# Layer 1 of a two-layer recurrent block on eight cores: another order of its steps, another plan of PSUM banks, and other steps on GpSimd

### Which function is being tuned?

```python
q = elu(q) + 1; k = elu(k) + 1                    # 16 heads of 64
k = k / sum(k); q = q / sum(q)
denom_acc = cumsum(k, axis=2)
shifted = denom_acc one step back, 0 at the first
key_denom = sum(shifted * k), 1 at the first step
beta = sigmoid(beta) * key_denom
k = k / (key_denom + EPS)
denominator = sum(denom_acc * q)
# each step: v_old = W k; W += beta (v - v_old) k^T; out = W q
layer_out = SCALE * out / (denominator + EPS)
s = layer_norm(h + layer_out @ w_o.T, ln_g, ln_b)
# experts
p = top 2 of softmax(x @ Wr + br), scaled to sum 1
g = silu(sum over the chosen: p * (gelu(x @ W1 + b1) @ W2 + b2))
x = x + s * g
```

### Which lines change?

GpSimd makes all four feature products whole, and four small steps that sum the ranks of the experts; halving sums leave it. VectorE computes the coefficients from sums that are not normalised. The last expert's output, the layer norm and the gate are worked per sequence, with the layer norm formed ahead of the gate. ScalarE takes the first relu in two halves and copies the values of sequence 0 earlier. On TensorE the down product and attention output of sequence 1 stand ahead of the projections, and the head transposes and output products stand earlier among the expert tiles; the expert layer and the values use other banks. The core of the diff:

```diff
 FT = FF1 // P
 NF = EXPERTS * FT
 SMALL = HEADS + EXPERTS
-HEADS_AT = 13
+HEADS_AT = (8, 14)
+OUT_AT = (10, 16)
 POOL_HEADS = 10
-BIAS_AT = 7
+BIAS_AT = 10
 NB = 3 * HD + SMALL
 EPS = 1e-5
...
         GU_SLOTS = (YY, R0)
         QK_SLOTS = (R1, R0, HH, YY)
         X1T_SLOTS = (R0[:, 0:P], HH[:, 512:512 + P])
-        V_SLOTS = (R1, HH)
-        H = [R0[:, 0:512], R0[:, 512:1024]]
-        Y = (YY[:, 0:256], YY[:, 256:512], YY[:, 512:768], R0[:, 0:256])
+        V_SLOTS = (R1, R0)
+        H = [HH[:, 0:512], HH[:, 512:1024]]
+        Y = ((YY[:, 0:128], YY[:, 128:256]), (YY[:, 256:384], YY[:, 384:512]), (YY[:, 512:640], YY[:, 640:768]),
+             (R0[:, 0:128], R0[:, 512:640]))
...
             product(0, 0, 1)
-            halve(0)
-            halve_features(2)
-            halve_features(3)
             product(1, 1, 2)
-            halve(1)
+            product(2, 1, 3)
+            pool.wait_ge(compared, 2)
+            pool.wait_ge(const_ready, 6)
+            gp.tensor_tensor(eq[:, :, :, :], eq[:, :, :, :], lower[:, :, :].unsqueeze(1).broadcast_to([P, SEQS, EXPERTS, EXPERTS]),
+                             ALU.mult).then_inc(rank_step, 1)
+            pool.wait_ge(rank_step, 1)
+            gp.tensor_tensor(gt[:, :, :, :], gt[:, :, :, :], eq[:, :, :, :], ALU.add).then_inc(rank_step, 1)
+            pool.wait_ge(rank_step, 2)
+            gp.tensor_tensor(g2[:, :, :, :], gt[:, :, :, 0:2], gt[:, :, :, 2:4], ALU.add).then_inc(rank_step, 1)
+            pool.wait_ge(rank_step, 3)
+            gp.tensor_tensor(rank[:, :, :], g2[:, :, :, 0], g2[:, :, :, 1], ALU.add).then_inc(rank_ready, 1)
+            product(3, 2, 3)
...
-            pool.wait_ge(gate_ready, 1)
-            gp.tensor_tensor(gbias[:, :, :], gm[:, :, :], ROWS[:, D:2 * D].unsqueeze(1).broadcast_to([P, SEQS, D]), ALU.mult).then_inc(gbias_part, 1)
-            pool.wait_ge(gbias_part, 1)
-            gp.tensor_tensor(gbias[:, :, :], gbias[:, :, :], x1[:, :, :], ALU.add).then_inc(gbias_ready, 1)
             rstd_out(1)
...
@@ -467,9 +464,9 @@
             raised(q_h, sg[:, 1, :], slice(FF0, 2 * FF0), h_scaled, 2, h_abs)
             tanh_down(0)
             copy_pT1(1)
+            copy_at(1)
+            copy_hidden(1)
             copy_x1T(0)
-            copy_hidden(1)
-            copy_at(1)
             tanh_down(1)
@@ -478,10 +475,13 @@
                 sc.activation(EX[:, n, :], QK_SLOTS[n][:, :], ACT.Relu, scale=-1.0).then_inc(qk_relu, 1)
             def exp(n):
-                act.wait_ge(qk_relu, n + 1)
+                act.wait_ge(qk_relu, n + 2)
                 sc.activation(EX[:, n, :], EX[:, n, :], ACT.Exp, scale=-1.0).then_inc(qk_exp, 1)
-            relu(0)
+            act.wait_ge(q0_half, 1)
+            sc.activation(EX[:, 0, 0:512], QK_SLOTS[0][:, 0:512], ACT.Relu, scale=-1.0).then_inc(qk_relu, 1)
+            act.wait_ge(qk_done, 1)
+            sc.activation(EX[:, 0, 512:HD], QK_SLOTS[0][:, 512:HD], ACT.Relu, scale=-1.0).then_inc(qk_relu, 1)
             exp(0)
             copy_x1T(1)
...
@@ -509,21 +509,22 @@
                 if f >= 8:
                     act.wait_ge(mlp2_done, f // FT - 1)
                 sc.activation(HT_SLOTS[f % 8], H[f % 2][:, 0:2 * P], ACT.Gelu, bias=B1[:, f:f + 1]).then_inc(hT_ready, 1)
-                if f == FT:
+                if f == 1:
                     act.wait_ge(v_done, 1)
                     sc.activation(V0, V_SLOTS[0][:, :], ACT.Copy).then_inc(v0_copied, 1)
                 if f == BIAS_AT:
                     act.wait_ge(gwT_done, 1)
                     sc.activation(gwT[:, :, :], by_seq(YY[0:EXPERTS, 768:1024]), ACT.Copy).then_inc(gwT_copied, 1)
-                if f == BIAS_AT + 2:
+                if f == BIAS_AT + 1:
                     act.wait_ge(bias_done, 1)
                     sc.activation(mo[:, 1, :, :], by_seq(YY[:, 512:768]), ACT.Copy).then_inc(bias_copied, 1)
-                if f in (HEADS_AT, HEADS_AT + 1):
-                    copy_oT(0, f - HEADS_AT)
-            copy_oT(1, 0)
-            copy_oT(1, 1)
-            act.wait_ge(moe_summed, 1)
-            sc.activation(tm[:, :, :], mo[:, 1, :, :], ACT.Tanh).then_inc(moe_tanh, 1)
+                for t in range(SEQS):
+                    if f == HEADS_AT[t]:
+                        copy_oT(t, 0)
+                        copy_oT(t, 1)
+            for t in range(SEQS):
+                act.wait_ge(moe_summed, t + 1)
+                sc.activation(tm[:, t, :], mo[:, 1, t, :], ACT.Tanh).then_inc(moe_tanh, 1)
...
@@ -842,8 +831,9 @@
             features(0)
             s0 = sum_features(0)
             features(1)
+            s1 = sum_features(1)
+            need(s1)
+            kp = mark(v.tensor_tensor(pp[:, 0, :], fs[:, 0, :], fs[:, 1, :], ALU.mult))
             dve.wait_ge(small_copied, 1)
             dve.wait_ge(rows_in, 16)
             link(v.tensor_tensor(lg[:, :, :], sm[:, :, HEADS:SMALL],
@@ -851,100 +841,76 @@
             link(v.tensor_reduce(lmax[:, :], lg[:, :, :], axis=X_AX, op=ALU.max))
             v.tensor_tensor(ls[:, :, :], lg[:, :, :], lmax[:, :].unsqueeze(2).broadcast_to([P, SEQS, EXPERTS]),
                             ALU.subtract).then_inc(logits_ready, 1)
             full = [P, SEQS, EXPERTS, EXPERTS]
             other = lg[:, :, :].unsqueeze(2).broadcast_to(full)
             theirs = lg[:, :, :].unsqueeze(3).broadcast_to(full)
...
-            k = mark(v.tensor_tensor(eq[:, :, :, :], eq[:, :, :, :], lower[:, :, :].unsqueeze(1).broadcast_to(full), ALU.mult))
-            s1 = sum_features(1)
+            v.tensor_tensor(gt[:, :, :, :], other, theirs, ALU.is_gt).then_inc(compared, 1)
+            v.tensor_tensor(eq[:, :, :, :], other, theirs, ALU.is_equal).then_inc(compared, 1)
+            dve.wait_ge(beta_tanh, 1)
+            kb = mark(v.tensor_scalar(sig[:, :, :], tb[:, :, :], 0.5, 0.5, ALU.mult, ALU.add))
+            features(2)
+            sum_features(2)
+            features(3)
+            d = dot(0, 0)
+            s3 = sum_features(3)
+            need(d)
+            k = mark(v.scalar_tensor_tensor(zz[:, 0, :], pp[:, 0, :], EPS, dots[:, 0, :], ALU.mult, ALU.add))
+            kc = mark(v.scalar_tensor_tensor(ww[:, 2, :], sig[:, 0, :], SCALE1 / (1 + EPS), dots[:, 0, :], ALU.mult, ALU.mult))
             need(k)
...
-            features(2)
...
+            k = mark(v.reciprocal(rz[:, 0, :], zz[:, 0, :]))
+            need(s3)
+            kp = mark(v.tensor_tensor(pp[:, 1, :], fs[:, 1, :], fs[:, 3, :], ALU.mult))
             need(k)
...
+            link(v.tensor_tensor(cc[:, 0, :], ww[:, 2, :], rz[:, 0, :], ALU.mult))
+            dve.wait_ge(v0_copied, 1)
+            weigh(OV[:, 0, :], 0, 0).then_inc(o0_ready, 1)
+            kt = mark(v.scalar_tensor_tensor(pp[:, 2, :], pp[:, 1, :], EPS, fs[:, 2, :], ALU.mult, ALU.mult))
+            d = dot(3, 1)
+            need(d)
+            k1 = mark(v.tensor_tensor(nn[:, 1, :], dots[:, 3, :], fs[:, 3, :], ALU.mult))
+            d = dot(1, 2)
+            need(k1)
+            kn = mark(v.tensor_tensor(nn[:, 2, :], nn[:, 1, :], pp[:, 2, :], ALU.add))
+            kv = mark(v.scalar_tensor_tensor(zz[:, 2, :], nn[:, 1, :], SCALE1 / (1 + EPS), sig[:, 0, :], ALU.mult, ALU.mult))
+            need(d)
+            k = mark(v.scalar_tensor_tensor(zz[:, 1, :], pp[:, 1, :], EPS, dots[:, 1, :], ALU.mult, ALU.add))
+            dve.wait_ge(rank_ready, 1)
             dve.wait_ge(lexp_ready, 1)
+            kw = mark(v.scalar_tensor_tensor(wsel[:, :, :], rank[:, :, :], float(TOPK), lexp[:, :, :], ALU.is_lt, ALU.mult))
             need(k)
...
-            features(3)
+            k = mark(v.reciprocal(rz[:, 1, :], zz[:, 1, :]))
+            need(kw)
+            kw = mark(v.tensor_reduce(wsum[:, :], wsel[:, :, :], axis=X_AX, op=ALU.add))
             need(k)
...
-            p2 = own_product(2, 2, 3)
+            k = mark(v.tensor_tensor(rz[:, 1, :], dots[:, 1, :], rz[:, 1, :], ALU.mult))
+            need(kw)
+            kw = mark(v.reciprocal(wsum[:, :], wsum[:, :]))
             need(k)
...
-            d0 = halved_dot(0)
...
+            k = mark(v.scalar_tensor_tensor(ww[:, 0, :], rz[:, 1, :], SCALE1, sig[:, 1, :], ALU.mult, ALU.mult))
+            need(kw)
             v.scalar_tensor_tensor(gw[:, :, :], wsel[:, :, :], 0.5, wsum[:, :].unsqueeze(2).broadcast_to([P, SEQS, EXPERTS]),
                                    ALU.mult, ALU.mult).then_inc(gates_ready, 1)
...
-            p3 = own_product(3, 1, 3)
...
-            d2 = own_dot(2, p2)
...
-            k = mark(v.tensor_reduce(fs[:, 2:4, :], FH[:, :, :].rearrange("p n (h d) -> p n h d", d=DH // 2), axis=X_AX, op=ALU.add))
...
             need(k)
...
-            d3 = own_dot(3, p3)
+            link(v.scalar_tensor_tensor(ww[:, 1, :], rz[:, 1, :], 1 / (1 + EPS), ww[:, 0, :], ALU.mult, ALU.mult))
+            link(v.tensor_tensor(ww[:, 1, :], ww[:, 1, :], sig[:, 0, :], ALU.mult))
+            need(dot(2, 3))
```

(179 more changed lines are left out.)

59 lines of the change are left out of this document (1 added, 58 removed).

### Where does the old version spend its time?

The page is one execution under the profiler, slowest core; times in us unless marked ns, Lnnn a source line. Parts: engine busy times, 40 slices in busy tenths (PEclk is TensorE's granted clock), DMA queues, the critical chain, the costliest instruction groups (busy, mean ns, idle before and its releaser), DMA issues.

```text
span 91.5 us, 1096 instructions; the slowest of 8 cores (88.1 to 91.5 us)
## 1 busy us (share of the span) xinstructions
PE 69.7 (76%) x337; PEld 48.7 (53%) x337; DVE 71.4 (78%) x196; ACT 43.0 (47%) x93; POOL 31.0 (34%) x36
## 2 busy tenths in 40 slices
PE   3960046986878999899829969953999999999900
PEld 3950025463242555499616334422559899999900
DVE  0014299899999999795850699999999999999581
ACT  0150038058960522988314689894237555703200
POOL 4004041596916130000030200953499700311190
PEclk9999555579999999999999999999589999999998
DMA  0898999999993000000000000000000000000001
GB/s 8 193 153 220 303 286 397 362 298 297 295 306 124 0 0 0 0 11 0 0 0 0 0 0 0 0 0 0 0 0 7 0 0 4 0 0 0 0 0 57
DMA packets 3501, 7.60 MB, mean 83 GB/s; under 512 B 420, under 2 KB 936, under 8 KB 3368
## 3 DMA queue, kind: packets, MB, share of 16 engines
q1 hardware_dynamic: 2712, 5.97, 20.6%
q10 hardware_dynamic: 784, 1.57, 7.3%
HBM read 7.41 MB, written 0.13 MB: 82 GB/s over the span
## 4 chain that ended last, share of the span: by engine, by line
DVE 39%; PE 34%; DMA 10%; ACT 5%; POOL 4%; issue 3%; ACTq 1%; POOLq 1%; DVEq 0%
DMA X<-in_x 10%; PE R L1193 7%; PE YY L1207 6%; PE HH L1152 6%; DVE KCS L664 5%; DVE ls L852 2%; PE R L1207 2%; DVE smax L703 2%; PE R L1232 2%; PE R L1115 2%; DVE st L549 2%; DVE WGU L594 2%; ACT PRT L424 2%; PE YY L1134 1%; POOL rstd L318 1%
## 5 line engine op out<-in xcount | busy, mean ns | idle before, releaser
L549 DVE BATCH_NORM_STATS2 st<-X 128x6 f32<-128x128 f32 x16 | 3.5, 277 | 9.4 <-DMA X<-in_x 9.4
L1193 PE MATMUL R<-x1T,W 128*128 128x256 f32 x32 | 9.9, 401 | 0.2 <-ACT hT L511 0.2
L1043 PE MATMUL R<-ident,XN_ROPE 128*128 128x128 f32 x16 | 4.4, 369 | 6.8 <-DVE XN_ROPE L572 6.6
L274 POOL TENSOR_TENSOR rstd<-ve,minus_half 128x4 f32<-128x4 f32 x4 | 4.3, 1066 | 12.8 <-DVE ve L564 12.8
L1043 PEld LDWEIGHTS R<-ident,XN_ROPE 128*128 128x128 f32 x16 | 2.7, 175 | 10.4 <-DVE XN_ROPE L572 7.4
L378 ACT ACTIVATE XN_ROPE<-X,nmr,rstd 128x128 f32<-128x128 f32 x12 | 5.0, 486 | 6.7 <-DVE nmr L569 6.7
L1152 PE MATMUL HH<-WB,x1T 128*128 128x512 f32 x8 | 5.4, 794 | 2.9 <-DVE KCS L820 2.6
L1193 PEld LDWEIGHTS R<-x1T,W 128*128 128x128 f32 x32 | 5.7, 205 | 3.1 <-issue 2.3
L318 POOL TENSOR_TENSOR rstd<-ve,minus_half 128x1 f32<-128x1 f32 x2 | 1.3, 669 | 17.0 <-DVE ve L780 17.0
L511 ACT ACTIVATE hT<-R,B 128x256 f32<-128x256 f32 x8 | 3.7, 471 | 6.4 <-PE R L1193 5.6
L323 POOL TENSOR_TENSOR PRT<-KCS 128x1024 f32<-128x1024 f32 x2 | 4.7, 2368 | 4.4 <-DVE KCS L820 4.4
(11 more groups left out here) (249 smaller groups left out, 195.3 us busy)
## 6 DMA issues: line engine op xcount, KB each, us to landing
WB<-in_w_qkvb SPq DMA_DIRECT2D x1, 1546.0 KB, 17.1
W<-in_w SPq DMA_DIRECT2D x1, 1024.0 KB, 19.0
X<-in_x ACTq DMA_DIRECT2D x2, 256.0 KB, 9.3
XN_ROPE<-in_rope SPq DMA_DIRECT2D x1, 512.0 KB, 12.8
XN_ROPE<-in_rope ACTq DMA_DIRECT2D x1, 512.0 KB, 16.1
WO<-in_w_o SPq DMA_DIRECT2D x1, 512.0 KB, 18.8
WGU<-in_w_gate_up SPq DMA_DIRECT2D x1, 384.0 KB, 9.0
WA<-in_w_attn ACTq DMA_DIRECT2D x1, 384.0 KB, 11.8
```

What stands on the lines that cost most here:

```text
L274: gp.tensor_tensor(rstd[:, cols], ve[:, cols], minus_half[:, :], ALU.pow).then_inc(rstd_ready, 1)
L549: return v.bn_stats(st[:, col, :], X[:, col // 2, col % 2, :])
L1043: last = tr(XT_SLOTS[n][:, (2 * t + i) * P:(2 * t + i + 1) * P], XN[:, 2 * n + i, t, :], ident[:, :])
L1193: mm(H[f % 2][:, 0:2 * P], W1[:, f * P:(f + 1) * P], x1T[:, :, :].rearrange("p t k -> p (t k)"), start=True, stop=True).then_inc(mlp1_done, 1)
```

### What were the times without the change?

| | us |
|---|---|
| time, median of 3 runs (lowest, highest) | 94.01 (92.91, 94.67) |
| the profiled execution: its own time | 93.34 |
| the profiled execution: span of the slowest core | 91.5 (cores 88.1 to 91.5) |

### What did the forecast say?

Three chains were taken to bound layer 1: sequence 1's wait for its down product, VectorE's unresting stretch with stalls behind GpSimd, and the end behind the last expert product. Gains 2.0 + 1.2 = 3.2 us; 94.0 - 3.2 = 90.8, range 88.8 to 93.4.

### Faster or slower?

Run time went down by 2.7%.

| | before | after |
|---|---|---|
| time, median (lowest, highest), us | 94.01 (92.91, 97.78) of 5 | 91.10 (90.16, 92.59) of 5 |
| ratio after / before, 95% interval | | 0.9725 (0.9664 to 0.9785) |
| profiled execution: time, us | 93.34 | 90.16 |
| profiled execution: span, us | 91.5 | 88.4 |

The kernel is faster by 2.6 us by the ratio (0.0275 of 94.0); the two medians lie 2.9 us apart. Ratios leave out executions in which the cores of one die ran at a lower TensorE clock than the others; two of the experiments, where half or more of the executions were like that, have no ratio and are judged by their traces.

The account below looks back on a forecast made before the run.

Parts of the forecast that it names:

- Early start: Start of layer 1: with down(1) ahead of the projections, the chain to the first features starts about 1.3 us earlier.
- Stalls behind GpSimd: VectorE beside GpSimd's four products of 2.36 us each: its stalls shrink but don't vanish; no size given.
- its arithmetic is about neutral: VectorE: two products and some small steps leave, a full feature sum and wider dot reductions come: near zero.
- First heads at 69 us, second at 78.5: End of VectorE's stretch: first heads at about 69 us, where before they were ready at 76.87; second at 78.5.
- Its rival: Features and weighings also stall behind products, first heads 73 us or later, TensorE idles, then half clock: 94.6 us; no own chance.
- A wait of TensorE of 2 to 3 us for the first heads, at expert tile 8: TensorE starts the experts about 4 us earlier, then waits at expert tile 8, perhaps 2 to 3 us.
- TensorE's end: Behind the last heads, output-side groups of about 0.9 and 2.0 us, expert products about 4: end 85.1 instead of 87.05.
- The tail behind TensorE: After TensorE's end: from 2.5 us to a weighting, a tanh and two vector steps, 1.3 us.
- The sum: Gains of 2.0 us at TensorE's end and 1.2 us in the tail: 3.2 us, 94.0 to 90.8.

### Why was the prediction right in its time and wrong in several of its terms?

The forecast was 90.8 us, 3.2 below 94.0; measured were 91.1 us and a ratio of 0.9725, 2.6 us. The forecast added two gains: TensorE ends 2.0 us sooner, and the tail behind it is 1.2 us shorter. Times below that are counted "from the variance of sequence 0" start at the step on VectorE just ahead of the changed part; "the end" is that of the last VectorE step.

**Main cause.** TensorE ends 2.34 us earlier, counted from the variance of sequence 0 (38.79 instead of 41.13 us), and the last VectorE step 2.26 earlier. Two things feed it. First, layer 1 starts earlier, with the down product ahead of the projections: with that start alone put back (TensorE's order, ScalarE's copies and first relu) the end came 1.16 us later. Second, VectorE's stretch from features to heads is shorter (25.40 us instead of 28.95). With its and GpSimd's old work put back, and with it the old banks and later places for heads and output products on TensorE, the end came 2.76 us later, 2.49 of which are not the banks'; that is later than in the kernel before, too. Both parts also spare TensorE a pause behind which it often ran at half clock, for 1.1 to 1.7 us. These amounts don't add up to 2.26, since each was measured with the rest of the change in place. The new tail and the new order of TensorE need each other: with the old tail alone put back the end came 1.81 us later. The early start alone on the kernel before was not run, and neither was the new placing of heads and output products by itself.

**Early start, forecast 1.3 us, right within 0.3.** The first features came 1.03 us sooner, and undoing it cost 1.16 on the cores that kept their clock.

**Stalls behind GpSimd shrink but don't vanish, right.** VectorE's small steps beside GpSimd stood about 6.5 us before (2.10, 1.15, 1.00, 0.47 and 2.30, less 0.1 each) and about 2.9 after (1.18, 0.30 and 1.71, likewise). That is the 3.6 us by which VectorE's stretch from first features to second heads shrank (28.95 to 25.40); its arithmetic is about neutral, as forecast.

**First heads at 69 us, second at 78.5, wrong by 2.2 and 1.0.** On the timeline of before, for which these were forecast (variance of sequence 0 at 45.92 us), they came at 66.84 and 77.55. With the early start as forecast, first features at 51.9, that allows VectorE 17.1 and 26.6 us from them to the heads; measured were 14.7 and 25.4. The forecast showed no working for this stretch, so which part of it was mis-sized stays open. Its rival, first heads at 73 us or later because forming features and weighing values stand behind each product too, didn't come about: they read one operand from PSUM and took 1.22 us beside a product, as without one. The Trainium skill, "SBUF — State Buffer", section "Who interferes with whom", says that a VectorE instruction with at most one SBUF input, outside the two-port modes, doesn't contend with GpSimd, and that one with two SBUF inputs does when GpSimd reads SBUF. The trace agrees: 1.22 us for the first kind, while steps of 8 to 32 elements of the second kind took up to 2.10 us, until GpSimd's operation was done. The longest stall before, 2.30 us, was of a step with one SBUF input; whether it ran in a two-port mode no run here shows.

**A wait of TensorE of 2 to 3 us for the first heads, at expert tile 8, wrong.** It waited 0.2 us. It did pause later in small pieces (0.81, 0.37 and 0.21 us for ScalarE's copies), and so used 20.24 us from the first second-layer expert product to its end, against 18.11 before. That gave back about half of the 4.47 us by which the experts started sooner.

**TensorE's end, forecast 2.0 us earlier, near in size (2.34) and wrong in its path.** The forecast counted it from the second heads: their arrival at 78.5 us plus 0.9, 2.0 and about 4 us of work (which add up to 85.4 us, where it wrote 85.1). They don't set it. With one 16-element step moved so that the second heads were ready 1.3 us sooner, TensorE's end came 0.1 us later. After, TensorE is busy with its own order, but for small waits for ScalarE, from the first heads on. That the heads came sooner and the work behind them took longer (7.16 us instead of 6.6) let the number come out near: that is luck.

**The tail behind TensorE shrinks from 2.5 to 1.3 us, wrong.** It stayed: 2.51 before, 2.59 after. The forecast took the tail to hang on TensorE's last product. It hangs on the output product of sequence 1, which ends 2.2 us before TensorE does, and from which VectorE needs 4.82 us for layer norm, expert sums, gate and residual. The same 4.8 us stood there with the old start, with the old banks, and with the old vector work. With VectorE's last steps alone in another order it was 4.16, and TensorE's end the same.

**Not in the sum at all: the clock.** Before, the granted clock fell to 0.50 behind TensorE's pause of 2.57 us (2.79 on one core) on all eight cores: a pair of value projections took 1.75 us there, and 1.02 in the kernel with the old vector work on a core that kept its clock. On three cores it fell at the start of layer 1 too. After, neither pause is left and the clock stays at 1.00 up to TensorE's end on all cores. Of the fall on all cores, at most 0.6 us reached the end before, by an estimate: TensorE began to transpose the first heads at 77.47 us, and they had been ready at 76.87, so with a full clock it would have stood there waiting.

**The sum against the trace.** From the variance of sequence 0 to the last VectorE step the gain was 2.26 us, 0.9 less than the sum: TensorE's end gave 0.3 more and the tail 1.3 less. That the median came within 0.3 us of the forecast is in part luck, as executions of one kernel differ by 2 us and more.

**The bank plan** had no place in the sum, rightly: with the old banks alone put back the kernel took 90.75 us (ratio 0.968, 0.958 to 0.978), and the end came 0.27 us later.

### What carries over to other kernels?

When VectorE and GpSimd work side by side, put VectorE's reductions and its steps with a PSUM operand beside GpSimd's long operations, and small steps with two SBUF operands before or after them: an operation of 8 elements took 2.1 us in the wrong place. This pays only where VectorE is what others wait for: with a stall of 1.5 us taken away behind the first heads, the end stayed where it was. For a tail, find the operand with the longest row of steps behind it and count from there, not from TensorE's end. And count times of one kernel against another from a step just ahead of the change: here that took out 0.9 us which the change had no part in.

### What did the hardware show that was not expected?

The same pause of TensorE led to half clock on some cores and not on others, in one execution. A pause of 1.97 us was followed by a fall to a clock of 0.50 on three of eight cores in the kernel before and on five of eight with the old start. One of about 2.6 us was followed by it on eight of eight before. With the old vector work it was on two cores, both of a die whose other cores ran at 0.81, and not on the four of the other die. Where other cores kept their clock, those with a fall ended 1.1 to 1.7 us after them. The Trainium skill, "TensorE: Matmul & The Clock Gate", section "What's actually happening", has the gate at two levels, 1.2 and 2.4 GHz; a stretch of 2 us at 0.50 and pairs of projections that took 1.91 us instead of 1.02 agree.

Only the engine that came second paid. All four products kept their 2.36 us while VectorE's small steps stood; in the kernel before, the halving sums of GpSimd that began just after one of VectorE's own products took 2.31 and 2.20 us, the two others 1.28 and 1.26.
